# A chunked recurrence written out: keys and queries spread by DMA, no GpSimd in the loop

## The chip, the cores and the metric

The kernel runs on one core of a Trainium2 chip, in fp32 throughout. The metric is the device time of one execution, in microseconds (us); the time of a kernel is the median of its runs. Profiles show one execution: PE is TensorE (PEld its weight loads), DVE is VectorE, ACT is ScalarE, POOL is GpSimd and SP is SyncE, which issues the transfers here.

## The reference

Four blocks follow one another, each with a residual and a layer norm: a gated linear attention, a feed-forward with a router and low-rank experts, a chunked test-time-training recurrence ("ttt"), and a mixture of experts. x has 2 sequences of 1024 tokens with 512 features. The change is in the third block and in the projections ahead of it. With 16 heads of 32 features and chunks of 16 tokens:

```python
def step(S, inp):                       # S: 2 sequences x 16 heads x 32 x 32
    qi, ki, vi, ei = inp                # one chunk of 16 tokens
    kh = einsum('bchd,bhde->bche', ki, S)
    target = vi - ki
    mu = mean(kh, -1, keepdims=True)
    rstd = rsqrt(var(kh, -1, keepdims=True) + EPS)
    kh_hat = (kh - mu) * rstd
    g = w * kh_hat + b - target
    gw = g * w
    v_new = (gw - mean(gw, -1) - kh_hat * mean(gw * kh_hat, -1)) * rstd
    A = where(tri, einsum('bchd,bshd->bhcs', qi, ki), 0) * eta
    qh = einsum('bchd,bhde->bche', qi, S) - einsum('bhcs,bshe->bche', A, v_new)
    o = qi + _ln(qh, w, b)
    S = S - einsum('bchd,bche->bhde', ki * ei[..., None], v_new)
    return S, o
```

S starts at zero, and v_new has no mean over its last axis, so S and kh have none either.

## The kernel before

Each block is a stage (`gated_recurrence`, `lora_and_projections`, `ttt_recurrence`, `attention_output`, `experts`); all engines meet in a barrier between stages, and each stage takes its data from DRAM. On each engine the order is written out by hand, with semaphores.

`lora_and_projections` (L677) goes over 16 tiles of 128 tokens, two in flight: while one tile (front) is in the feed-forward, the one before it (back) is in the projections. TensorE multiplies by the split weights (`exact3`, L91 to L93) and turns the tiles (L992). Of the tile in back VectorE makes the normed keys kn (L939), the targets te = v - k (L954) and the queries q3 (L949); ScalarE copies the turned keys and queries to kT and qT (L840, L847), does the sigmoids, and splits the next x1 (`lead_x1`, L794), whose rest is VectorE's `trail_x1` (L881), which TensorE's next `ffn` waits for. GpSimd adds the bias (L767) and writes eta (L773). SP stores x2, q3, qT, kT, te and sg.

`ttt_recurrence` (L1070) has 8 rounds of ST = 8 chunks, 64 chunks in all. 128 partitions hold 2 sequences x 4 heads x 16 tokens; the 4 groups g of heads lie along the free dimension. SP loads kT and qT of a round as they are (cK, cQ, L1125), te in 8 pieces (L1133) and stores qh in two halves of 8 pieces (L1142). GpSimd makes bw = (b - te) * w and neta = -eta for half a round (L1179 to L1184), and for every chunk four multiplications with a mask (`spread`, L1166) that put the chunk's 16 keys and queries of each head on the diagonal of dense blocks KB[n] and QB[n], 64 columns for each sequence and group.

In a chunk VectorE goes from kh (in PSUM) to u = eta * v_new: s1 and xc (L1243, L1244) take off the mean, sq and s2 (L1245, L1246) sum the squares, ScalarE takes the root sd (L1221), the reciprocal rs follows (L1249), then hat, t, gw, p, r1, r2, v1, q, v2 and u (L1254 to L1271); ub (L1272) is u on the columns of its sequence, am (L1275) the masked scores. TensorE first multiplies the next chunk's keys with the state (`keys_times_state`, L1290) and this chunk's queries (L1330). When u is there, it adds cross times u to the next kh (L1336), so that kh need not wait for the new state, then updates the state (L1341, with the turned keys kb as weights) and the output (L1346). For the next chunk it makes the scores (L1295), the turned keys (L1356) and the products of its keys with those of the chunk after it (`keys_times_next`, L1299). ScalarE copies kb, cross, S and qh out of PSUM (L1208, L1213, L1218, L1225). An fp32 product on TensorE shows as two records, each with a weight load.

Of the kernel before, what the change touches and what calls it, by code (L numbers as in the profile page):

```python
# [676 lines left out]
def lora_and_projections(nc, K, bank, a):  # L677
# [25 lines left out]
    te = ph.sb2("te", [P, HG, KC, DH + 1])  # L703
    g1, g1T = ph.sb2("g1", [P, DH]), ph.sb2("g1T", [DH, P])
    qT, kT = ph.sb2("qT", [P, D]), ph.sb2("kT", [P, D])
    s = {}
    for n, per in [("x1_in", 16), ("xb", 1), ("x1T", 1), ("x1h", 1), ("x1l", 1), ("lm", 1), ("lg", 1), ("top", 1),
                   ("idx", 1), ("idf", 1), ("m1", 1), ("mask", 1), ("neg", 1), ("ex", 1), ("em", 1), ("tot", 1), ("inv", 1),
# [4 lines left out]
                   ("eta_e", 1), ("eta_1", 1), ("qe", 1), ("q_e", 1), ("q_l", 1), ("sg_e", 1), ("sg_l", 1),  # L713
                   ("stored", 16 * 6)]:
        s[n] = ph.counters_of_two(n, per)
    nx = [Norm(ph, "nx", b, 1e-5) for b in range(2)]
    consts = ph.counter("consts", 16 * 5)
    ones_made = ph.counter("ones", 1)

    with nc.Block() as block:  # L720
# [4 lines left out]
        def _(sp):  # L725
            for t, src in ((ident, K["ident"]), (base_b, a["base_b"]), (router_b, a["router_b"]), (order, K["order"]),
                           (wg2, a["Wg2"])):
# [30 lines left out]
        def _(pool):  # L758
# [16 lines left out]

            with_bias(1, 1)
            with pool.Fori(1, NT) as i:
                with_bias(0, i)
                rates(1, i)
                with_bias(1, i + 1)  # L780
                rates(0, i)
            with_bias(0, NT)
            rates(1, NT)
            rates(0, NT)

        @block.scalar
        def _(act):
# [47 lines left out]
            def turned(b, i, more):  # L835
# [4 lines left out]
                nc.scalar.copy(kT[b][:], bk[b][1][:]).then_inc(s["kT"][b].sem, 1)  # L840
# [6 lines left out]
                nc.scalar.copy(qT[b][:], bk[b][2][:]).then_inc(s["qT"][b].sem, 1)  # L847
# [29 lines left out]
        def _(dve):  # L877
# [51 lines left out]
            def keys(b, i):  # L929
# [8 lines left out]
                step("kr", b, i, nc.vector.tensor_tensor(kw[b][:, 4], kw[b][:, 3], kw[b][:, 2], ALU.mult))  # L938
                step("kn", b, i, nc.vector.tensor_tensor(heads_of(kn[b][:]), heads_of(bk[b][3][:]),  # L939
# [16 lines left out]

            def half(front, back, more=True):
# [13 lines left out]
                if front:  # L971
                    norm_apply(*front)
                if back and more:
# [96 lines left out]
def ttt_recurrence(nc, K, bank, a):  # L1070
# [4 lines left out]

    ST, NI = NCH, NT
    HALF = ST // 2
    ph = Phase(nc, "ttt")
    bS, bH, bQ, bA, bK, bC = bank[0:6]
    G = KC  # L1080
    R64 = HG * TTT
    ident = ph.sb("ident", [P, P])
    tri = ph.sb("tri", [P, R64])
    w_row, b_row, w2 = ph.sb("w_row", [P, G, DH]), ph.sb("b_row", [P, G, DH]), ph.sb("w2", [P, G, DH])
    seq, own = ph.sb("seq", [P, 2]), ph.sb("own", [P, HG])
    zero = ph.sb("zero", [P, 2 * P])
    cK, cQ = ph.sb("cK", [P, B, G, ST * TTT]), ph.sb("cQ", [P, B, G, ST * TTT])
    te = ph.sb("te", [P, ST, G, DH + 1])
    bw = ph.sb("bw", [P, ST, G, DH])
    neta = ph.sb("neta", [P, ST, G])  # L1090
    KB = [ph.sb(f"KB{r}", [P, G, B, HG, TTT]) for r in range(ST)]
    QB = [ph.sb(f"QB{r}", [P, G, B, HG, TTT]) for r in range(ST)]
    S = ph.sb("S", [P, G, B, DH])
    kb = ph.sb("kb", [P, G, P])
    am = ph.sb("am", [P, G, R64])
    u = ph.sb("u", [P, G, DH])
    ub = ph.sb("ub", [P, G, B, DH])
    cross = ph.sb("cross", [P, G, P])
    qh = ph.sb("qh", [R64, ST, B, G, DH])
    c1, c2, c3, c4, c5, c6 = (ph.sb(f"c{k}", [P, G, DH]) for k in range(6))  # L1100
    eps = ph.sb("eps", [P, 1])
    m = ph.sb("m", [P, 8, G])
    re = ph.sb("re", [P, G])
    s = {n: ph.counter(n, per) for n, per in
         [("cK", 16 * 4), ("te", 16 * 8), ("bw1", 2), ("bw", 2), ("neta", 2), ("blocks", ST), ("S", ST), ("KH", ST), ("QS", ST),
          ("A", ST), ("KT", ST), ("kb", ST), ("am", ST), ("s1", ST), ("xc", ST), ("sq", ST), ("s2", ST), ("sd", ST), ("rs", ST),
          ("re", ST), ("xw", ST), ("hat", ST), ("t", ST), ("gw", ST), ("r1", ST), ("p", ST), ("r2", ST), ("v1", ST), ("q", ST),
          ("v2", ST), ("u", ST), ("ub", ST), ("KK", ST), ("cross", ST), ("KS", ST), ("SU", ST), ("AU", ST), ("qh", ST), ("stored0", 16 * 8), ("stored1", 16 * 8)]}
    consts = ph.counter("consts", 16 * 6)
    zeroed = ph.counter("zeroed", 2)  # L1110
    w2_made = ph.counter("w2", 1)
    s0_made = ph.counter("s0", 1)

    with nc.Block() as block:
        @block.sync
        def _(sp):
            for t, src in ((ident, K["ident"]), (tri, K["tri"]), (w_row, a["ln_w"]), (b_row, a["ln_b"]), (seq, K["seq"]),
                           (own, K["own"])):
                sp.dma_start(t[:] if len(t.shape) < 3 else t[:].rearrange("p g d -> p (g d)"), src).then_inc(consts.sem, 16)

            def load(i):
                sp.wait_ge(s["blocks"].sem, s["blocks"].last(i))
                for b in range(B):
                    for dst, name in ((cK, "kT"), (cQ, "qT")):
                        sp.dma_start(dst[:, b].rearrange("p g t -> p (g t)"), a[name][bass.ds((i * 2 + (b - 2)) * P, P), :]).then_inc(s["cK"].sem, 16)  # L1125
                sp.wait_ge(s["bw"].sem, s["bw"].last(i))
                sp.wait_ge(s["neta"].sem, s["neta"].last(i))
                for b in range(B):
                    for j in range(HG):
                        rows = a["te"][bass.ds((i * 2 + (b - 2)) * P, P), :]  # L1130
                        src = rows.rearrange("(c t) (j e) -> j t c e", t=TTT, j=HG)[j]
                        r = b * R64 + j * TTT
                        sp.dma_start(te[r:r + TTT].rearrange("t c g e -> t c (g e)"), src).then_inc(s["te"].sem, 16)  # L1133

            def store(i):

                for f in range(2):
                    sp.wait_ge(s["qh"].sem, s["qh"].part(i, (f + 1) * HALF))
                    for b in range(B):
                        for j in range(HG):  # L1140
                            rows = a["qh"][bass.ds((i * 2 + (b - 2)) * P + f * HALF * TTT, HALF * TTT), :]
                            sp.dma_start(rows.rearrange("(c t) (j e) -> j t c e", t=TTT, j=HG)[j],  # L1142
                                         qh[j * TTT:(j + 1) * TTT, f * HALF:(f + 1) * HALF, b].rearrange("t c g e -> t c (g e)")).then_inc(s[f"stored{f}"].sem, 16)

            load(1)
            with sp.Fori(2, NI + 1) as i:
                load(i)
                store(i - 1)
            store(NI)
            for f in range(2):  # L1150
                sp.wait_ge(s[f"stored{f}"].sem, s[f"stored{f}"].now(NI))

        @block.gpsimd
        def _(pool):
            ph.credit(pool)
            nc.gpsimd.memset(zero[:], 0.0).then_inc(zeroed.sem, 1)
            nc.gpsimd.memset(cross[:], 0.0).then_inc(zeroed.sem, 1)
            pool.wait_ge(zeroed.sem, zeroed.now(1))
            pool.wait_ge(consts.sem, consts.now(1))

            def spread(n):

                for b in range(B):
                    for src, dst in ((cK, KB[n]), (cQ, QB[n])):
                        shape = [P, G, HG, TTT]
                        last = nc.gpsimd.tensor_tensor(  # L1166
                            dst[:, :, b], src[:, b, :, n * TTT:(n + 1) * TTT].unsqueeze(2).to_broadcast(shape),
                            own[:].unsqueeze(1).unsqueeze(3).to_broadcast(shape), ALU.mult)
                last.then_inc(s["blocks"].sem, 1)

            with pool.Fori(1, NI + 1) as i:
                pool.wait_ge(s["te"].sem, s["te"].now(i))
                pool.wait_ge(s["cK"].sem, s["cK"].now(i))
                for f in range(2):

                    pool.wait_ge(s["re"].sem, s["re"].part(i, (f + 1) * HALF - ST))
                    pool.wait_ge(s["gw"].sem, s["gw"].part(i, (f + 1) * HALF - ST))
                    c = slice(f * HALF, (f + 1) * HALF)
                    nc.gpsimd.tensor_tensor(bw[:, c], b_row[:].unsqueeze(1).to_broadcast([P, HALF, G, DH]), te[:, c, :, 0:DH],  # L1179
                                            ALU.subtract).then_inc(s["bw1"].sem, 1)  # L1180
                    nc.gpsimd.tensor_tensor(neta[:, c], zero[:, 0:HALF * G].rearrange("p (c g) -> p c g", g=G), te[:, c, :, DH],
# [1220 lines left out]
```

## Time and profile before

| | us |
|---|---|
| median of 3 runs | 2978.57 (2972.7 to 2980.86) |
| the profiled execution | 2973.48 |
| its span | 2971.7 |
| TensorE busy, of the span | 2421.9 |
| VectorE | 1761.9 |
| ScalarE | 1064.2 |
| GpSimd | 1176.6 |

Busy times are sums over stages with different limits, and a busy TensorE is not TensorE at its peak, as its products overlap. The span starts with the first instruction; the rest of the execution's time lies around it. Times in rows are from the span's start.

### The profile page before, as it was taken

What the parts mean: (1) busy time and instruction counts of PE and PEld (TensorE: products, weight loads), DVE (VectorE), ACT (ScalarE), POOL (GpSimd) and SP (SyncE); (2) the same over time, 40 slices, a digit from 0 to 9 for tenths busy, and PEclk for the clock granted to TensorE, in tenths of its full rate; (3) what the DMA queues carried; (4) which work ended last, traced back from release to release, by engine and by line L of the source; (5) the groups of instructions that cost most, each with busy time, mean ns of one, the idle gap of its engine ahead of it and who ended that gap; (6) DMA issues with size and microseconds to landing.
All of it is one profiled execution on the core that took longest, in us unless ns stands there. A gap on an engine that the chain in (4) does not pass through costs nothing. (4 is left out here: it accounts for less than half of the span.)

```text
span 2971.7 us, 49606 instructions
## 1 busy us (share of the span) xinstructions
PE 2421.9 (81%) x17848; PEld 2103.4 (71%) x17848; DVE 1761.9 (59%) x3708; ACT 1064.2 (36%) x2039; POOL 1176.6 (40%) x1072
## 2 busy tenths in 40 slices
PE   8999984998957999994444489869999999999950
PEld 6888863777747888884332367659999989999940
DVE  4555554444428888885666375245655565566558
ACT  3222212333322333332222311135555555555533
POOL 3444440000024353441222005756656666666631
PEclk9999986888868889887656699979999999999975
DMA  2000102222221211112232500033233552333137
GB/s 96 33 33 33 33 19 96 94 77 74 78 82 30 50 31 30 31 29 68 90 100 95 186 11 1 1 106 134 75 132 133 192 195 87 113 130 124 57 127 289
DMA packets 119655, 252.29 MB, mean 85 GB/s; under 512 B 34089, under 2 KB 52521, under 8 KB 113037
## 3 DMA queue, kind: packets, MB, share of 16 engines
q1 hardware_dynamic: 71421, 131.10, 13.5%
q0 software_dynamic: 44480, 115.41, 11.6%
q10 hardware_dynamic: 3680, 4.82, 0.5%
q8 instruction: 45, 0.74, 0.1%
q14 instruction: 29, 0.24, 0.0%
HBM read 275.47 MB, written 81.10 MB: 120 GB/s over the span
## 5 line engine op out<-in xcount | busy, mean ns | idle before, releaser
L91 PE MATMUL bank<-routed_xh,routed_guh 128*128 128x256 f32 (+1 forms) x1536 | 437.1, 285 | 27.9 <-DVE routed_xl L2104 27.9
L92 PE MATMUL bank<-routed_xh,routed_gul 128*128 128x256 f32 (+1 forms) x1536 | 436.9, 284 | 0.0
L93 PE MATMUL bank<-routed_xl,routed_guh 128*128 128x256 f32 (+1 forms) x1536 | 434.5, 283 | 0.0
L2138 DVE TENSOR_TENSOR routed_gul<-routed_guf,routed_guh 128x2816 fp32r<-128x2816 f32 x64 | 198.0, 3093 | 248.5 <-ACT routed_guh L2081 248.5
L91 PEld LDWEIGHTS bank<-routed_xh,routed_guh 128*128 128x128 f32 (+1 forms) x1536 | 279.9, 182 | 35.9 <-issue 33.5
L2022 POOL DMA_INDIRECT routed_x<-mid_x,routed_xi x132 | 274.2, 2077 | 56.0 <-issue 53.3
L93 PEld LDWEIGHTS bank<-routed_xl,routed_guh 128*128 128x128 f32 (+1 forms) x1536 | 281.6, 183 | 0.0
L92 PEld LDWEIGHTS bank<-routed_xh,routed_gul 128*128 128x128 f32 (+1 forms) x1536 | 279.7, 182 | 2.1
L2031 POOL DMA_INDIRECT mid_y<-routed_y,routed_yi x132 | 138.7, 1051 | 246.0 <-ACT routed_y L2097 223.4
L1818 POOL DMA_INDIRECT mid_slots<-moe_pair,moe_slot x96 | 99.4, 1035 | 206.6 <-DVE moe_slot L1745 177.6
L2081 ACT CAST routed_guh<-routed_guf 128x2816 fp32r<-128x2816 f32 x64 | 163.5, 2554 | 33.2 <-DMA routed_guf<-in_GU,routed_wi 30.8
L2091 ACT CAST routed_ih<-routed_sil 128x256 fp32r<-128x256 f32 (+1 forms) x192 | 78.0, 406 | 240.2 <-DVE routed_sil L2143 240.2
L91 PE MATMUL bank<-routed_dnh,routed_ih 128*128 128x512 f32 (+1 forms) x384 | 157.0, 409 | 0.0
L92 PE MATMUL bank<-routed_dnh,routed_il 128*128 128x512 f32 (+1 forms) x384 | 151.0, 393 | 0.0
L93 PE MATMUL bank<-routed_dnl,routed_ih 128*128 128x512 f32 (+1 forms) x384 | 150.4, 392 | 0.0
L773 POOL TENSOR_TENSOR ffn_te<-ffn_kw 128x16 f32<-128x16 f32 x16 | 3.5, 219 | 345.0 <-DVE ffn_kw L946 345.0
L339 POOL TENSOR_TENSOR gla_kvm<-gla_kvm,gla_Sh 128x512 f32<-128x512 f32 x64 | 87.2, 1363 | 101.0 <-DVE gla_kvm L481 97.2
L1179 POOL TENSOR_TENSOR ttt_bw<-ttt_b_row,ttt_te 128x512 f32<-128x512 f32 x16 | 19.6, 1222 | 250.2 <-DVE ttt_c L1257 241.9
L2149 DVE TENSOR_TENSOR routed_il<-routed_sil,routed_ih 128x256 fp32r<-128x256 f32 (+1 forms) x192 | 82.8, 431 | 60.4 <-ACT routed_ih L2091 60.4
L2146 DVE TENSOR_TENSOR routed_dnl<-routed_dnf,routed_dnh 128x1536 fp32r<-128x1536 f32 x64 | 112.2, 1752 | 3.8 <-ACT routed_dnh L2089 3.8
L1336 PE MATMUL bank<-ttt_u,ttt_cross 128*128 128x32 f32 x512 | 74.6, 292 | 45.8 <-DVE ttt_u L1271 45.8
L1218 ACT COPY ttt_S<-bank 128x256 f32<-128x256 f32 x64 | 23.8, 372 | 236.7 <-PE bank L1341 236.7
(468 smaller groups left out, 6699.7 us busy)
## 6 DMA issues: line engine op xcount, KB each, us to landing
last_y<-mid_y SPq DMA_DIRECT2D x16, 1536.0 KB, 9.8
mid_te<-ffn_te SPq DMA_DIRECT2D x16, 264.0 KB, 2.4
ttt_te<-mid_te SPq DMA_DIRECT2D x64, 66.0 KB, 3.7
gla_xT<-in_xT SPq DMA_DIRECT2D x16, 256.0 KB, 3.1
gla_xt<-in_x SPq DMA_DIRECT2D x16, 256.0 KB, 2.9
mid_x<-gla_x SPq DMA_DIRECT2D x16, 256.0 KB, 2.0
ffn_x<-mid_x SPq DMA_DIRECT2D x16, 256.0 KB, 3.1
mid_x<-ffn_x SPq DMA_DIRECT2D x16, 256.0 KB, 3.2
```

Source lines behind the costliest of these rows:

```text
L91: pe.matmul(out, hi(c), whi(c), start=start and c == 0, stop=False, skip_group_check=True)
L92: pe.matmul(out, lo(c), whi(c), start=False, stop=False, skip_group_check=True)
L93: last = pe.matmul(out, hi(c), wlo(c), start=False, stop=stop and c == n - 1, skip_group_check=True)
L339: nc.gpsimd.tensor_tensor(kvm[:, c], kvm[:, c], Sh[:, c], ALU.add).then_inc(s["sum"], 1)
L1818: nc.gpsimd.indirect_dma_start(a["slots"], bass.IndirectOffsetOnAxis(ap=slot6[:, n, j:j + 1], axis=0), pair[:, n, j], None).then_inc(given ...
L2022: nc.gpsimd.indirect_dma_start(x[q][:, h], None, a["x3"], bass.IndirectOffsetOnAxis(ap=xi[q][:, h:h + 1], axis=0)).then_inc(x_in[q], 16)
L2031: nc.gpsimd.indirect_dma_start(a["y"], bass.IndirectOffsetOnAxis(ap=yi[q][:, h:h + 1], axis=0), y[q][:, h], None, bounds_check=B * L * TOP ...
L2081: nc.scalar.copy(guh[q][:].rearrange("p a c n -> p (a c n)"), guf[q][:]).then_inc(s["guh"].sem, 1)
L2091: nc.scalar.copy(ih[r][0:m, c], sil[(3 * r + c) % 2][0:m]).then_inc(s["ih"].sem, 1)
L2138: nc.vector.tensor_tensor(gul[q][:].rearrange("p a c n -> p (a c n)"), guf[q][:], guh[q][:].bitcast(F32).rearrange("p a c n -> p (a c n)") ...
L2146: nc.vector.tensor_tensor(dnl[r][:].rearrange("p c n -> p (c n)"), dnf[r][:], dnh[r][:].bitcast(F32).rearrange("p c n -> p (c n)"), ALU.su ...
L2149: nc.vector.tensor_tensor(il[r][0:m, c], sil[k][0:m], ih[r][0:m, c].bitcast(F32), ALU.subtract).then_inc(s["il"].sem, 1)
```

## The change

In `lora_and_projections`:
- ScalarE writes kT and qT with the token's place in the chunk outermost and the chunk innermost (`steps_inside`), and one more copy of the keys, kk, with the head group innermost. SP stores kk too.
- te is no longer v - k alone: GpSimd makes (b - te) * w from it in two passes (`goals`), VectorE the mean over a head (`means`), and GpSimd takes that off (`centred`). So bw comes centred from DRAM.

In `ttt_recurrence`:
- All 64 chunks are written out, without loops. GpSimd only zeroes buffers at the start.
- KQ[f] holds the blocks of 8 chunks of keys and queries, two of them in turn; the zeros are written once, and 8 transfers put the keys and queries on the diagonals. Its order within a partition is sequence, place of head, token, group, chunk (`[P, 2, B, HG, TTT, G, ST]`), so a chunk's 64 columns for TensorE stand 32 elements apart. The weights of the state update come likewise from kk (columns 4 elements apart); the transposes, their copy out of PSUM and the buffers KB, QB and kb go.
- kh isn't centred: s1 and xc go, and ScalarE makes the squares from PSUM (`deviation`); r1 and v1 come ahead of the root, on kh * w * w.
- The products cross times u and am times u, the keys times the next keys and the queries times the state are made for each sequence on its own 64 partitions and columns. The output is stored from 128 partitions, once a round.
- kh has two banks (`bH[n % 2]`), and te, kk and qh two buffers.

```diff
@@ lora_and_projections
+    def steps_inside(v):
+        return v.rearrange("p (t g n) -> p g n t", t=TTT, g=KC)
...
+            def goals(b, i):
+                pool.wait_ge(s["te"][b].sem, s["te"][b].now(i))
+                body = te[b][:, :, :, 0:DH]
+                nc.gpsimd.tensor_tensor(body, b_all[:].rearrange("p (j g d) -> p j g d", j=HG, g=KC), body, ALU.subtract).then_inc(s["tb"][b].sem, 1)
+                pool.wait_ge(s["tb"][b].sem, s["tb"][b].now(i))
+                nc.gpsimd.tensor_tensor(body, body, w_all[:].rearrange("p (j g d) -> p j g d", j=HG, g=KC), ALU.mult).then_inc(s["tw"][b].sem, 1)
...
-                nc.scalar.copy(kT[b][:], bk[b][1][:]).then_inc(s["kT"][b].sem, 1)
+                nc.scalar.copy(steps_inside(kT[b][:]), steps_outside(bk[b][1][:])).then_inc(s["kT"][b].sem, 1)
+                nc.scalar.copy(kk[b][:].rearrange("p (j d g) -> p g j d", j=HG, d=DH), by_chunk(kn[b][:])).then_inc(s["kk"][b].sem, 1)
                 if more:
                     lead_x1(b, i + 1)
...
                 if front:
                     norm_apply(*front)
+                if back:
+                    means(*back)
                 if back and more:
                     trail_x1(back[0], back[1] + 1)
@@ ttt_recurrence
+    KQ = ph.sb2("KQ", [P, 2, B, HG, TTT, G, ST])
+    kk = ph.sb2("kk", [P, ST, HG, DH, G])
...
+    def keys(n, g, b):
+        f, r = place(n)
+        return KQ[f][:, 0, b, :, :, g, r].rearrange("p j t -> p (j t)")
...
+                sp.wait_ge(cleared[f], 2)
+                if i >= 2:
+                    sp.wait_ge(s["QS"], ST * (i - 1))
+                    sp.wait_ge(s["KK"], ST * (i - 1))
+                for k, name in enumerate(("kT", "qT")):
+                    src = rows(name, i).rearrange("(b j d) c -> j d b c", b=B, j=HG)
+                    for j in range(HG):
+                        dst = KQ[f][j * DH:(j + 1) * DH, k, :, j].rearrange("d b t g n -> d b (t g n)")
+                        sp.dma_start(dst, src[j]).then_inc(in_KQ[f], 16)
...
+            def deviation(n):
+                act.wait_ge(s["KH"], n + 1)
+                if n:
+                    act.wait_ge(s["r2"], n)
+                nc.scalar.activation(c2[:].rearrange("p g e -> p (g e)"), bH[n % 2][:, 0:P], ACT.Square).then_inc(s["sq"], 1)
+                act.wait_ge(s["s2"], n + 1)
+                nc.scalar.activation(m[:, 2], m[:, 1], ACT.Sqrt, scale=1.0 / DH, bias=eps[:, 0:1]).then_inc(s["sd"], 1)
...
+            for n in range(STEPS):
+                f, r = place(n)
+                kh = bH[n % 2][:, 0:P].rearrange("p (g e) -> p g e", g=G)
+                dve.wait_ge(s["sq"], n + 1)
+                nc.vector.tensor_reduce(m[:, 1], c2[:], AX, ALU.add).then_inc(s["s2"], 1)
+                nc.vector.tensor_tensor(c3[:], kh, w2[:], ALU.mult).then_inc(s["xw"], 1)
...
+            def keys_times(out, n, other, made):
+                for g in range(G):
+                    for b in range(B):
+                        last = pe.matmul(out[half(b), g * R64:(g + 1) * R64], keys(n, g, b), other(g, b),
+                                         start=True, stop=True, skip_group_check=True)
+                last.then_inc(s[made], 1)
...
+            for n in range(STEPS):
+                f, r = place(n)
+                pe.wait_ge(s["S"], n + 1)
+                if n + 1 < STEPS:
+                    keys_times_state(n + 1).then_inc(s["KS"], 1)
+                if n:
+                    pe.wait_ge(s["qh"], n)
+                queries_times_state(n)
+                pe.wait_ge(s["u"], n + 1)
+                if n + 1 < STEPS:
+                    pe.wait_ge(s["cross"], n + 1)
                     for g in range(G):
                         for b in range(B):
+                            last = pe.matmul(bH[(n + 1) % 2][half(b), g * DH:(g + 1) * DH], cross[half(b), g, :], u[half(b), g, :],
+                                             start=False, stop=True, skip_group_check=True)
+                    last.then_inc(s["KH"], 1)
+                    pe.wait_ge(s["ub"], n + 1)
                     for g in range(G):
+                        last = pe.matmul(bS[:, g * B * DH:(g + 1) * B * DH], kk[f][:, r, :, :, g].rearrange("p j d -> p (j d)"),
+                                         ub[:, g].rearrange("p b e -> p (b e)"), start=False, stop=False, skip_group_check=True)
+                    last.then_inc(s["SU"], 1)
+                pe.wait_ge(s["am"], n + 1)
...
+                last.then_inc(s["AU"], 1)
+                if n + 1 < STEPS:
+                    prepare(n + 1)
```

## Rows read from the trace of the kernel before

**Rows 1.** L1271; windows: length, busy PE, PEld, DVE, ACT, POOL, clock, DMA, GB/s.

```profile
L1271 DVE TENSOR_TENSOR ttt_u<-ttt_c,ttt_re x64: 291/292/586, 903.8 to 1365.8; 128x128 f32<-128x128 f32 x64
...
904.00:1366.00 462.00, 427.95 (x5288) 405.40 (x5289) 384.87 (x1198) 143.88 (x378) 183.73 (x274) 0.88 0.14 32
1336.00:1366.00 30.00, 30.00 (x424) 28.52 (x423) 25.02 (x96) 11.45 (x30) 0.00 (x0) 1.00 0.05 9
```

**Rows 2.** Timeline of one chunk, weight loads: start us, us, engine, line, tiles, shape.

```profile
1001.07 0.97 PEld L1336 LDWEIGHTS bank<-ttt_u,ttt_cross 128*128 128x128 f32 x8
...
1001.96 0.97 PEld L1341 LDWEIGHTS bank<-ttt_ub,ttt_kb 128*128 128x128 f32 x8
...
1003.00 0.54 PEld L1346 LDWEIGHTS bank<-ttt_ub,ttt_am 128*64 128x64 f32 x8
...
1003.40 0.60 PEld L1295 LDWEIGHTS bank<-ttt_QB,ttt_KB 128*64 128x64 f32 x16
...
1004.07 0.42 PEld L1356 LDWEIGHTS bank<-ttt_ident,ttt_KB 128*128 128x128 f32 x4
...
1004.46 0.97 PEld L1299 LDWEIGHTS bank<-ttt_KB 128*128 128x128 f32 x8
...
1005.55 0.55 PEld L1290 LDWEIGHTS bank<-ttt_S,ttt_KB 128*64 128x64 f32 x16
...
1006.01 1.01 PEld L1330 LDWEIGHTS bank<-ttt_S,ttt_QB 128*64 128x64 f32 x16
...
1007.07 0.97 PEld L1336 LDWEIGHTS bank<-ttt_u,ttt_cross 128*128 128x128 f32 x8
```

**Rows 3.** The same timeline, VectorE's chain and ScalarE's root.

```profile
1002.19 0.29 DVE L1243 TENSOR_REDUCE ttt_m<-bank 128x4 f32<-128x128 f32 x1 [0.58 <-PE bank L1336]
...
1003.16 0.29 DVE L1246 TENSOR_REDUCE ttt_m<-ttt_c 128x4 f32<-128x128 f32 x1
...
1003.48 0.30 ACT L1221 ACTIVATE ttt_m<-ttt_m,ttt_eps 128x4 f32<-128x4 f32 x1
...
1003.81 0.18 DVE L1249 RECIPROCAL ttt_m<-ttt_m 128x4 f32<-128x4 f32 x1
...
1004.10 0.28 DVE L1254 TENSOR_TENSOR ttt_c<-ttt_c,ttt_m 128x128 f32<-128x128 f32 x1
...
1004.30 0.28 DVE L1256 TENSOR_TENSOR ttt_c<-ttt_c,ttt_m 128x128 f32<-128x128 f32 x1
...
1006.52 0.29 DVE L1271 TENSOR_TENSOR ttt_u<-ttt_c,ttt_re 128x128 f32<-128x128 f32 x1
```

**Rows 4.** Timeline a chunk later, VectorE beside GpSimd.

```profile
1012.49 1.30 POOL L1184 TENSOR_TENSOR ttt_bw<-ttt_bw,ttt_w_row 128x512 f32<-128x512 f32 x1
1012.70 1.24 DVE L1267 SCALAR_TENSOR_TENSOR ttt_c<-ttt_c 128x128 f32<-128x128 f32 x1
```

**Rows 5.** Lines L1656 (dense), L1712 (64 bytes apart), L1356 (dense), L1980 (8 bytes apart).

```profile
1727.21 4.43 DVE L1656 TENSOR_TENSOR moe_c<-moe_c,moe_low 128x4096 f32<-128x4096 f32 x1
...
1769.60 7.36 DVE L1712 TENSOR_TENSOR moe_c<-moe_each,moe_low 128x4096 f32<-128x4096 f32 x1
...
L1356 PEld LDWEIGHTS bank<-ttt_ident,ttt_KB x256: 137/142/230, 909.7 to 1369.6; 128*128 128x128 f32 x128
...
L1980 PEld LDWEIGHTS bank<-moe_ident,moe_table x4: 197/220/223, 1936.7 to 1937.1; 66*128 66x128 f32 x4
```

**Rows 6.** A VectorE fill, the issue of eight te loads, and their time to landing.

```profile
L2113 DVE MEMSET routed_zero<- x1: 1338/1338/1338, 1943.3 to 1943.3; 128x1536 f32 x1
...
869.46 3.68 SPq L1133 DMA_DIRECT2D ttt_te<-mid_te  x8
...
ttt_te<-mid_te SPq DMA_DIRECT2D x64, 66.0 KB, 3.7
```

**Rows 7.** Timeline of the projections, end of a half: trail_x1 and the turn of x2.

```profile
676.56 0.69 DVE L881 TENSOR_TENSOR ffn_xl<-bank,ffn_xh 128x512 fp32r<-128x512 f32 x1
...
678.39 1.06 PE L992 MATMUL bank<-ffn_ident,ffn_x 128*128 128x128 f32 x4
```

More of the change, by code:

```diff
@@ L1086, in ttt_recurrence @@
+    w_row, w2 = ph.sb("w_row", [P, G, DH]), ph.sb("w2", [P, G, DH])
     zero = ph.sb("zero", [P, 2 * P])
[L1087 to L1092, printed above, removed]
-    S = ph.sb("S", [P, G, B, DH])
-    kb = ph.sb("kb", [P, G, P])
@@ L1135, in store @@
[L1135 to L1143, printed above, removed]
+                        r = slice(b * R64 + j * TTT, b * R64 + (j + 1) * TTT)
@@ L1145, in _ @@
+                        sp.dma_start(dst[j], qh[i % 2][r].rearrange("t n g e -> t n (g e)")).then_inc(qh_out[i % 2], 16)
+            load(0)
             load(1)
[L1146 to L1149, printed above, removed]
+            for i in range(NI):
+                store(i)
+                if i + 2 < NI:
+                    load(i + 2)
             for f in range(2):
-                sp.wait_ge(s[f"stored{f}"].sem, s[f"stored{f}"].now(NI))
+                sp.wait_ge(qh_out[f], 16 * 8 * NI // 2)
@@ L1153, in _ @@
         @block.gpsimd
         def _(pool):
[L1155 to L1181, printed above, removed]
-                                            ALU.subtract).then_inc(s["neta"].sem, 1)
-                    pool.wait_ge(s["bw1"].sem, s["bw1"].part(i, f + 1))
-                    nc.gpsimd.tensor_tensor(bw[:, c], bw[:, c], w_row[:].unsqueeze(1).to_broadcast([P, HALF, G, DH]),
-                                            ALU.mult).then_inc(s["bw"].sem, 1)
-                    for n in range(f * HALF, (f + 1) * HALF):
-                        pool.wait_ge(s["QS"].sem, s["QS"].part(i, n + 1 - ST))
-                        spread(n)
@@ L1191, in _ @@
-            for n in range(2):
-                pool.wait_ge(s["QS"].sem, s["QS"].part(NI + 1, n + 1 - ST))
-                spread(n)
+            nc.gpsimd.memset(zero[:], 0.0).then_inc(s["zero"], 1)
+            nc.gpsimd.memset(kk[0][:], 0.0).then_inc(cleared[0], 1)
+            nc.gpsimd.memset(KQ[1][:], 0.0).then_inc(cleared[1], 1)
+            nc.gpsimd.memset(kk[1][:], 0.0).then_inc(cleared[1], 1)
         @block.scalar
         def _(act):
-            act.wait_ge(consts.sem, consts.now(1))
@@ L1280, in _, with half @@
         @block.tensor
         def _(pe):
-            pe.wait_ge(consts.sem, consts.now(1))
-            pe.wait_ge(zeroed.sem, zeroed.now(1))
-            pe.matmul(bS[:, 0:2 * P], zero[:, 0:P], zero[:], start=True, stop=False, skip_group_check=True).then_inc(s0_made.sem, 1)
+            def half(b):
+                return slice(b * R64, (b + 1) * R64)
             def keys_times_state(n):
@@ new lines, in prepare @@
+            def prepare(n):
+                keys_times(bA, n, lambda g, b: queries(n, g, b), "A")
+                if n + 1 < STEPS:
+                    if place(n + 1)[1] == 0:
+                        pe.wait_ge(in_KQ[place(n + 1)[0]], 16 * 8 * ((n + 1) // (2 * ST) + 1))
+                    keys_times(bC, n, lambda g, b: keys(n + 1, g, b), "KK")
+            pe.wait_ge(s["zero"], 1)
+            pe.matmul(bS[:, 0:2 * P], zero[:, 0:P], zero[:], start=True, stop=False, skip_group_check=True).then_inc(s["s0"], 1)
```

327 lines of the change are left out of this document (147 added, 180 removed), and 2 rows, old and new, of the table s.

## The prediction

> **What bounds the kernel now.** The page's slices come first: they show a run of stages with limits of their own, so the recurrence over 64 chunks is read by itself. The group of the line that makes u, once per chunk, gives its pace [rows 1]: first u at 903.8, last at 1365.8, so 63 steps in 462.0 us, 7.33 us each. In that stretch GpSimd works 183.7 us and the granted clock is 0.88 of full; in the last 30 us, where GpSimd does nothing, TensorE is busy all 30.00 us at clock 1.00 and does its five steps in 6.0 us each [rows 1]. So 84 us of the 462 are disturbance, and the rest is a step of 6.0 us.
>
> The timeline of such a clean step tells which engine sets it [rows 2, 3]. TensorE's weight loads, from start to start: cross 0.89 (1001.07 to 1001.96), state update 1.04, output update 0.40, scores 0.67, transposes 0.39, keys times next 1.09, keys times state 0.46, queries times state 1.06: 6.00 with no hole. VectorE's chain is a little shorter: first reduce at 1002.19, u ends at 1006.81, 4.62 us; from there to the next first reduce TensorE's cross takes 1.11 (1001.07 to 1002.19, its wait included), and about 0.06 lie between. That is 5.79. **TensorE binds by 0.2 us, VectorE stands just behind it.** The disturbance is seen in a VectorE instruction of usually 0.29 us that takes 1.24 us beside a GpSimd instruction of 1.30 [rows 4].
>
> **The change, part by part.**
>
> *GpSimd leaves the recurrence.* The four spreads per chunk and the bw/neta work go, so the 84 us of disturbance above a 6.0 step go with them, as far as the slowed steps are GpSimd's doing or the clock's after it. What is next late is the step itself, so I cost that.
>
> *VectorE's chain.* s1, xc and sq leave its head: from 1002.19 to 1003.16 that is 0.97 us. A Square on ScalarE takes their place: I take 0.30, the Sqrt's duration [rows 3], plus 0.07 of handing over. Of two VectorE instructions that depend on each other the second starts 0.32 after the first, of independent ones 0.20 after (1003.16 to 1003.48 on to ScalarE, 1004.10 to 1004.30) [rows 3]. Written out by that: s2 at 0, xw 0.20, r1 0.52, v1 0.84 (these hide the Sqrt, which used to end at 0.65), reciprocal 1.04, t 1.25, hat 1.45, gw 1.65, re 1.85, p 1.97, r2 2.29, q 2.61, v2 2.93, u 3.25, done 3.54. Add 0.06, a cross of 0.66 (16 small matmul records, each pair on its own half, taken as keys times state with its tail), 0.04, the Square 0.30: **4.6 us a step** where VectorE binds.
>
> *TensorE's work.* The four transposes go (0.39). Queries times state now alternates between the two halves as keys times state does: 1.06 becomes 0.46. Cross and output update become eight 64x64 products each: taken as 0.46 each, for 0.89 and 0.40. Keys times next becomes eight products of the scores' form: 0.67 for 1.09. With operands read as before the sum is 0.46+0.46+0.46+1.04+0.46+0.67+0.67 = **4.22 us**, under VectorE's 4.6.
>
> *The step innermost.* But keys and queries are no longer dense. One chunk's 64 columns now stand 128 bytes apart (4 groups times 8 steps, fp32), as weights of four of the product groups and as moving data of two of these; the kk weights of the state update stand 16 bytes apart. The trace of before has TensorE reading with a step only once, 8 bytes, at low clock: 220 ns a load, no more than the up to 230 of dense loads of 128 columns at low clock [rows 5]; so a small step costs nothing seen, and it says nothing of 128 bytes. The nearest row with a wide step is VectorE's: 4096 elements, one operand 64 bytes apart, take 7.36 us where the dense instruction takes 4.43, a ratio of 1.66, or 1.80 ns an element [rows 5]. So the bounds: below, nothing (4.22, VectorE binds at 4.6); above, every strided column costs 1.80 ns and the halves don't overlap: a load of 64 columns 115 ns, 64 of these loads 7.37, eight kk loads of 128 columns 1.84, and 0.92 that stay dense: 10.1 us. Between them: the ratio 1.66 on the strided groups, with the halves still overlapping as now: 0.77+0.77+1.12+1.12, the kk loads between 1.04 and 1.73, 0.92 dense: 5.7 to 6.4. The 1.80 ns with overlapping halves gives 7.37/2+1.84+0.92 = 6.4, the same place. I take **6.1**, as VectorE's row is the nearest and the overlap of halves is seen today (0.46 for keys times state against 1.06 for queries times state, the same shapes). TensorE then binds without holes, which in [rows 1] went with clock 1.00.
>
> The Trainium skill has a rule that speaks against this layout: SBUF — State Buffer, section "Door 1: The DMA port swizzle", says that an access which goes to another 16-byte line each time pays a penalty, which for fp32 begins beyond a step of four elements. By it the step is more than 4.22 us of TensorE work, though it gives no size; the VectorE row agrees with it (1.66 times), and no row here shows it on TensorE.
>
> *Its start.* The first u is at 903.8 now. VectorE must zero 8192 columns: at 1338 ns for 1536 [rows 6] that is 7.1 us, beside GpSimd's smaller fill; from about 869 this ends at 876. Then SP issues 24 loads where it had 12; eight te loads took 3.68, 0.46 each [rows 6], so the last is out at 887, lands 3.7 later [rows 6] at 891, and six dependent VectorE instructions on, u is done at 893: 11 us earlier. If transfers with these patterns land twice as late the gain is smaller; I take 9, bounds 0 and 11. Later loads have eight steps, some 37 us or more, for 32 issues of 0.46, 15 us: hidden. The stores of qh go out after eight steps instead of four, the same eight issues behind the last one: nothing.
>
> *The projections stage pays.* Per tile GpSimd gets three passes of 512 columns, VectorE a reduce, ScalarE one more copy (kk) and two that write with a step; SP one more store, behind a wait for kk and ahead of te and sg, and the whole is queued ahead of the next tile's store. ScalarE's additions stand ahead of the split of x1 (lead_x1), VectorE's wait for GpSimd (tw) stands ahead of trail_x1, and TensorE needs that result behind the turn of x2. Now trail_x1 ends at 677.25 and the turn of x2 starts at 678.39 and has some 0.4 to go [rows 7]: 1.5 us of cover. The additions, each priced as the 0.69 of a VectorE pass [rows 7], up to 1.15 if a step costs the ratio, are 0.7 to 2.1 on ScalarE, beside 0.9 on VectorE. Mostly covered: 0 to 16 us over 16 tiles, I take 4. Two more constant loads are in it.
>
> **The sum**, against the profiled execution (2973.5; the median of the runs is 2978.6, 0.17% above): 63 x 6.1 = 384 for 462, -78; start -9; projections +4: 2890.5. The median was 5 above, so **2895**. Its own range: 5.5 to 6.9 a step (346 or 435 for the 63) with the other bounds, 2850 to 2970.
>
> **Rivals.**
> - *Wide steps cost TensorE nothing.* VectorE's chain binds at 4.6: 63 x 4.6 = 290, -172; 2796, with the median's 5, 2801. For it: the 8-byte row, and that fp32 loads run slowly as they are (64 columns in the 66 ns of queries times state). Against: the VectorE row. TensorE would then have 0.4 us of holes per step; if the clock stayed at today's 0.88, 25 us more.
> - *The wide steps cost 1.80 ns a column and halves no longer overlap* (slower than before): 10.1 a step, +176, less 9, plus 4: 3145, 3150 with the 5. Place: weight loads of keys and queries. It decides from a step of 7.4 us on, that is from 61 ns per strided load of 64 columns where 29 is paid now. For it: 64 dense columns in 29 ns are four columns in 1.8 ns, and 1.80 ns is VectorE's price of one strided element; so both could be fetching four neighbours at that pace, and one where the others aren't wanted. Against: nothing shows that both engines are limited alike.
> - *The change doesn't rid VectorE of GpSimd, it moves it*: 48 passes now run beside VectorE in the projections. If each delays TensorE by 0.95 (1.24 less 0.29 [rows 4]), that is +46: with 6.1 a step some 2937. Against: TensorE's cover there and few two-input VectorE instructions on its path.
>
> **How the numbers follow.** Forecast 0.45, free steps 0.28, unoverlapped steps 0.20, moved contention 0.07. The likeliest is 2895. To leave out no more than 2 in 10 the range has to reach the free case and part of the slow one; as the slow price is a bound worked out from a row, I go to it: 2790 to 3150. A measurement of this kernel tells about 0.3% (9 us) from no change. Faster: 0.42 of the forecast's 0.45 (steps under 7.3), 0.28, 0.05: 0.75. Within: 0.03. Slower: 0.22.
>
> **What would show it.** In the profile after: u to u, first of all. If 4.6, with Square behind cross and VectorE without holes: free steps. If 5.5 to 6.5 with TensorE full: weight loads of keys at half a step read 1.3 to 2 times as long from start to start (45 to 60 ns where 29). If 7.5 or more: about 110 ns, and I am wrong on the overlap. VectorE's instructions in the recurrence should all be 0.28 to 0.30. The first u should end near 893 and the projections stage be no more than 16 us longer. A granted clock well under 1.00 in the recurrence, or holes of TensorE that end with its own instruction issue (the loops are written out now), would be a cause that I have priced at nothing.

## The result: slower by 0.95%

The changed kernel takes 3001.37 us (median of 9 runs), the kernel before 2975.19 beside it: a ratio of 1.0095, with a 95% interval of 1.0078 to 1.0111. The forecast was 2895, faster; the time lies inside the wide range, but outside the likeliest case's own, 2850 to 2970.

The profiled execution of after took 3002.98 us, its span 3001.2, 29.5 longer than before. First the line that makes u, and one window with the recurrence, with the columns of [rows 1]:

```profile
L1282 DVE TENSOR_TENSOR ttt_u<-ttt_c,ttt_re x64: 291/294/297, 891.7 to 1391.0; 128x128 f32<-128x128 f32 x64
...
892.00:1391.00 499.00, 498.94 (x6500) 483.27 (x6502) 260.14 (x1008) 99.94 (x314) 0.00 (x0) 0.68 0.23 37
```

Against [rows 1]: the first u comes 12.1 us earlier (891.7 for 903.8), the 63 steps take 499.3 for 462.0, 37.3 more, and from the last u to the end there are 4.3 more (1610.2 for 1605.9), nearly all in stages that the change doesn't touch; there the other changed kernels below lie between 1602.1 and 1609.9, so these 4.3 can be scatter. Together +29.5. A step is 7.93 us for 7.33. GpSimd is at 0.00 and VectorE's work fell from 384.87 to 260.14, as meant. But TensorE is now busy for 498.94 of 499.00 us, **without a hole, and yet at a granted clock of 0.68**, where it was 0.88.

A step in the timeline of weight loads (start, us, line, tiles, shape); the line numbers are of after: L1299 keys times state, L1306 queries times state, L1344 cross, L1349 state update, L1355 output update, L1313 scores and keys times next.

```profile
1009.86 1.06 PEld L1299 LDWEIGHTS bank<-ttt_S,ttt_KQ 128*64 128x64 f32 x16
1010.81 1.10 PEld L1306 LDWEIGHTS bank<-ttt_S,ttt_KQ 128*64 128x64 f32 x16
1011.95 0.54 PEld L1344 LDWEIGHTS bank<-ttt_u,ttt_cross 64*64 64x64 f32 x16
1012.54 1.94 PEld L1349 LDWEIGHTS bank<-ttt_ub,ttt_kk 128*128 128x128 f32 x8
1014.60 0.93 PEld L1355 LDWEIGHTS bank<-ttt_u,ttt_am 64*64 64x64 f32 x16
1015.59 2.41 PEld L1313 LDWEIGHTS bank<-ttt_KQ 128*64 128x64 f32 x32
1017.91 1.06 PEld L1299 LDWEIGHTS bank<-ttt_S,ttt_KQ 128*64 128x64 f32 x16
```

```profile
1010.00:1012.00 2.00, 2.00 (x38) 1.96 (x34) 0.00 (x0) 0.37 (x1) 0.00 (x0) 1.00 0.00 0
1018.00:1020.00 2.00, 2.00 (x38) 1.94 (x35) 0.00 (x0) 0.37 (x1) 0.00 (x0) 0.50 0.85 137
```

The two keys-times-state groups, 1009.86 and 1017.91, ran at clock 1.00 and 0.50 (the two windows, of after again) and took 1.06 both times. **The loads with a step don't go by the clock.** Over all 63 steps the medians from start to start, where the clock was full and where it was low, are 0.99 and 0.99 for keys times state, 1.14 and 1.14 for queries times state, 2.01 and 2.06 for the state update; only the two dense groups, cross and output update, take 0.58 and 1.00. Scores and keys times next take 2.31 at the low clock and never ran wholly at the full one here; in e2_kk_dense, below, they take 2.29 at full clock.

VectorE waits: its first reduce follows a hole of 3.46 us that ends with ScalarE's Square, for which ScalarE, too, waits (2.08 us, for cross on TensorE, until 1004.80). VectorE's instructions run undisturbed, as forecast: the 64 that make u take 291 to 297 ns.

```profile
1005.11 0.29 DVE L1251 TENSOR_REDUCE ttt_m<-ttt_c 128x4 f32<-128x128 f32 x1 [3.46 <-ACT ttt_c L1207]
```

### The profile page after: what moved, and what is told of

The parts are those of the page before. It is cut to its first block and busy times, and to the rows that moved or that the text cites. A ratio compares the mean times of both kernels' runs of the same rounds, so it can differ in the third digit from the quotient of the medians.

```text
span 3001.2 us, 50606 instructions
## 1 busy us (share of the span) xinstructions
PE 2490.6 (83%) x19044; PEld 2181.3 (73%) x19044; DVE 1653.8 (55%) x3547; ACT 1044.9 (35%) x1988; POOL 1045.8 (35%) x810
## 5 line engine op out<-in xcount | busy, mean ns | idle before, releaser
L2021 POOL DMA_INDIRECT routed_x<-mid_x,routed_xi x132 | 280.4, 2124 | 55.6 <-issue 53.1
L1313 PE MATMUL bank<-ttt_KQ 128*64 128x64 f32 x2032 | 163.9, 338 | 0.0
L1313 PEld LDWEIGHTS bank<-ttt_KQ 128*64 128x64 f32 x2032 | 151.0, 240 | 4.0 <-issue 0.2
L1251 DVE TENSOR_REDUCE ttt_m<-ttt_c 128x4 f32<-128x128 f32 x64 | 18.3, 286 | 217.3 <-ACT ttt_c L1207 217.3
L1349 PE MATMUL bank<-ttt_ub,ttt_kk 128*128 128x64 f32 x504 | 132.9, 419 | 0.0
L1349 PEld LDWEIGHTS bank<-ttt_ub,ttt_kk 128*128 128x128 f32 x504 | 122.3, 327 | 2.8
```

The costliest lines, as they stand in the source:

```text
L1313: last = pe.matmul(out[half(b), g * R64:(g + 1) * R64], keys(n, g, b), other(g, b), start=True, stop=True, skip_group_check=True)
L1349: last = pe.matmul(bS[:, g * B * DH:(g + 1) * B * DH], kk[f][:, r, :, :, g].rearrange("p j d -> p (j d)"), ub[:, g].rearrange("p b e -> p ...
L2021: nc.gpsimd.indirect_dma_start(x[q][:, h], None, a["x3"], bass.IndirectOffsetOnAxis(ap=xi[q][:, h:h + 1], axis=0)).then_inc(x_in[q], 16)
```

## The experiments

Theory A: a column that TensorE reads with a step has a price of its own, whatever the clock. Theory B: the low clock is the cause and comes from the new order of the work. Theory C: instruction fetch of the written-out loops, or the transfers. Steps are (last u - first u)/63 of one profile each; the clock comes from a window over the recurrence. Ratios are to the kernel before as it ran beside each (medians 2966.5 to 2975.2).

| kernel | step us | clock | time us | ratio to before (95%) |
|---|---|---|---|---|
| after | 7.93 | 0.68 | 3001.4 | 1.0095 (1.0078 to 1.0111) |
| e1_read_dense | 5.32 | 0.86 | 2835.7 | 0.9551 (0.9507 to 0.9595) |
| e2_kk_dense | 6.62 | 0.99 | 2913.3 | one run |
| e3_kq_dense | 6.83 | 0.68 | 2925.9 | one run |
| e4_kq_steps | 6.08 | 0.87 | 2888.7 | one run |
| e5_kk_steps | 7.44 | 0.80 | 2966.7 | one run |
| e6_moving_only | 5.22 | 0.99 | 2825.5 | one run |
| b1_still (an edit of before) | 6.52 | 0.96 | 2920.9 | one run |
| f4_su_halves | 6.81 | 0.93 | 2926.2 | 0.9847 (0.9819 to 0.9875) |
| f2_kk_pairs | 6.71 | 0.96 | 2917.4 | 0.9832 (0.9804 to 0.9859) |
| f1_pairs | 5.62 | 0.80 | 2841.3 | 0.9563 (0.9534 to 0.9592) |
| f5_pairs_halves | 5.33 | 0.79 | 2831.8 | 0.9525 (0.9493 to 0.9557) |
| f3_filler | 5.01 | 0.98 | 2814.7 | 0.9461 (0.9429 to 0.9493) |

**Dense reading, all, and one part each.** The views on KQ (here) and kk (alike, 128 columns of the 4096) are replaced; nothing else changes:

```diff
+    def columns(n, g, b, which, step):
+        f, r = place(n)
+        q = g * ST + r
+        flat = KQ[f][:, which, b].rearrange("p j t g n -> p (j t g n)")
+        return flat.rearrange("p (a c s) -> p a c s", c=R64, s=step)[:, q // step, :, q % step]
...
-        return KQ[f][:, 0, b, :, :, g, r].rearrange("p j t -> p (j t)")
+        return columns(n, g, b, 0, 1)
```

e1_read_dense. 

> The changed kernel, but TensorE reads keys, queries and kk as 64 or 128 neighbouring columns of the same buffers instead of columns 128 or 16 bytes apart. Transfers, order and waits are unchanged; the products are made of the wrong columns, so u, S and qh are not the reference's. Theory A (the reading with a step costs, about 2 ns a column whatever the clock): the groups fall to about 0.46+0.46+1.34+1.04+0.46+0.46 = 4.2 us at full clock, VectorE's chain binds at 4.6 to 5.2 a step, 63 steps take 290 to 330 us for 499, and the kernel takes 2790 to 2840 us. Theory B (the low granted clock is the cause, and it comes from the new order of TensorE's work, not from the steps): the clock stays near 0.68, dense groups take 1.4 to 1.8 times as long, 6 to 7.5 us a step, 2880 to 2975. Theory C (instruction fetch of the written-out loops or the transfers hold TensorE): 7.9 a step, 3000.

e2_kk_dense. 

> The changed kernel, but only the weights of the state update (kk) are read as 128 neighbouring columns; keys and queries keep their step of 128 bytes. Wrong columns of kk, so S is not the reference's. Theory A: the state update falls from 2.04 to 1.04 at full clock or 1.7 at the low one; TensorE still binds, so the step falls by 0.3 to 1.0, to 6.9 to 7.6 us, the kernel to 2940 to 2985. Theory B and C: 7.9 a step.

e3_kq_dense. 

> The changed kernel, but only keys and queries are read as 64 neighbouring columns; kk keeps its step of 16 bytes. Wrong columns of keys and queries. Theory A: keys times state 0.46 for 0.98, queries 0.46 for 1.14, scores and keys times next 1.34 for 2.25, all at full clock; TensorE about 5.3 us, the step 5.2 to 6.0, the kernel 2830 to 2885. Theory B: the clock stays at 0.68 and the step at 6.5 to 7.9. Theory C: 7.9.

With everything dense the step falls from 7.93 to 5.32, at the same transfers and the same written-out loops: C is out. It is a little over the 4.6 to 5.2 expected; the clock is 0.86. The whole recurrence of e2_kk_dense and of e3_kq_dense, with the columns as above:

```profile
892.70:1309.80 417.10, 416.77 (x6520) 404.66 (x6520) 260.23 (x1010) 99.87 (x314) 0.00 (x0) 0.99 0.27 45
891.90:1322.00 430.10, 430.01 (x6518) 415.30 (x6520) 259.98 (x1009) 99.54 (x314) 0.00 (x0) 0.68 0.27 43
```

With kk alone dense the step is 6.62 and the clock 0.99; there keys times state still takes 0.99, queries 1.16, scores and keys times next 2.29. So A holds at full clock, and B as the sole cause is out: B left 7.9 for e2. A's own number, 6.9 to 7.6, was missed too, on the good side, as the clock rose to 0.99. With keys and queries alone dense the step is 6.83, where A had 5.2 to 6.0 and B 6.5 to 7.9: the clock stays at 0.68 and makes the dense groups that it falls on dear (keys times state 0.85 for 0.47). So both are at work: the price of the step, and a low clock that comes with the strided kk. What the clock costs in after is worked out below.

**The price by the step.** One step for each round of 8 chunks, `step` as in the diff.

e4_kq_steps. 

> The changed kernel with kk read densely and keys and queries read with another step in each round of 8 chunks: 128, 64, 32, 16, 8, 4, 128, 4 bytes. Wrong columns in the rounds that are not of 128 bytes. It gives the price of a load of 64 columns for each step and whether the clock follows the step. Theory A: the loads of keys times state (62 ns at 128 bytes) fall toward 29 ns where neighbouring columns share a fetch, in the rounds of 8 and 4 bytes at the latest; 64 and 32 bytes cost what 128 costs; the clock rises where the loads get short. Theory B: loads go by the clock alone, not by the step: the same in all rounds.

e5_kk_steps. 

> The changed kernel with keys and queries read at their step of 128 bytes, and the kk weights of the state update read with another step in each round of 8 chunks: 16, 4, 8, 32, 64, 128, 16, 4 bytes (wrong columns of kk in the rounds that are not of 16). With dense kk and this step of keys the clock was 1.00 in the whole recurrence; with the 16-byte step and dense keys 0.69. Theory A1 (a load of 128 columns 16 or more bytes apart takes twice its time, and it is this load that brings the clock down): the state update is 1.04 us and the clock 1.00 in the rounds of 4 and 8 bytes; 2.0 us and 0.6 to 0.8 in the rounds of 16 to 128 bytes; step 6.6 in the former, 7.9 in the latter, 2955 to 2965 us in all. Rival A2 (the price grows with the step): 128 bytes dearer than 16, step over 9 there. Rival B2 (the clock goes by something else, such as the time since the stage began): no tie between the clock and the step of kk.

Medians from start to start, per load:

| step, bytes | 4 | 8 | 16 | 32 | 64 | 128 |
|---|---|---|---|---|---|---|
| keys times state, 64 columns, ns | 29 | 31 | 60 | 61 | 56 | 62 |
| state update, 128 columns, ns | 129 | 135 | 251 to 258 | 256 | 241 | 235 |

It is a cliff, not a slope: 8 bytes are as good as free, 16 cost the full price, about twice the dense load, and more bytes cost no more. So the price is as A1 has it, and A2 is out. Windows of e5_kk_steps, one for each round, with the columns as above (steps of 16, 4, 8, 32, 64, 128, 16, 4 bytes):

```profile
888.43:954.19 65.76, 65.75 (x832) 63.70 (x832) 33.78 (x130) 12.70 (x40) 0.00 (x0) 0.65 0.21 27
954.19:1007.13 52.94, 52.94 (x835) 51.42 (x833) 33.05 (x128) 12.73 (x40) 0.00 (x0) 1.00 0.29 54
1007.13:1060.25 53.12, 53.12 (x835) 51.60 (x833) 33.06 (x128) 12.72 (x40) 0.00 (x0) 1.00 0.30 50
1060.25:1124.10 63.85, 63.85 (x834) 61.98 (x832) 33.10 (x128) 12.72 (x40) 0.00 (x0) 0.71 0.24 45
1124.10:1188.13 64.03, 64.03 (x835) 61.98 (x833) 33.03 (x128) 12.69 (x40) 0.00 (x0) 0.65 0.19 41
1188.13:1249.85 61.72, 61.72 (x835) 59.97 (x833) 33.05 (x128) 12.72 (x40) 0.00 (x0) 0.72 0.24 47
1249.85:1312.45 62.60, 62.60 (x835) 60.91 (x833) 33.06 (x128) 12.71 (x40) 0.00 (x0) 0.78 0.30 44
1312.45:1352.22 39.77, 39.77 (x626) 38.63 (x624) 24.78 (x96) 9.55 (x30) 0.00 (x0) 1.00 0.03 6
```

TensorE is busy all the time in each of them, but the clock (third column from the end) is 1.00 where kk is 4 or 8 bytes apart and 0.65 to 0.78 elsewhere: B2 is out. kk isn't the only way to a low clock, though, as A1 had it: in e4_kq_steps, with kk dense and TensorE nearly full, the round with keys 32 bytes apart ran at 0.77, that with 128 at 1.00 (windows of the two rounds):

```profile
997.21:1051.89 54.68, 54.68 (x834) 52.80 (x833) 33.03 (x128) 12.69 (x40) 0.00 (x0) 0.77 0.33 49
1190.77:1241.51 50.74, 50.13 (x834) 48.55 (x832) 32.31 (x127) 12.71 (x40) 0.00 (x0) 1.00 0.26 48
```

What brings the clock down under a busy TensorE stays open: no run here separates the strided loads from the work that TensorE gets done beside them.

The Trainium skill (SBUF — State Buffer, "Door 1: The DMA port swizzle") wants two hits on a 16-byte line and names four fp32 as the step that is free; the runs agree with the first (two columns share a line at 8 bytes) and not with the second (16 bytes pay in full).

**Moving data.** All weights dense, `other(g, b)` with its step:

e6_moving_only. 

> The changed kernel with all weights read densely (keys, queries and kk as neighbouring columns, so the products are of wrong columns), while the moving data of the scores and of keys times next keep their step of 128 bytes. It tells whether moving data with a step cost TensorE too. The 32 loads of scores and keys times next take 2.29 us with both strided and 0.93 with both dense; keys times state, with only its weights strided, takes 62 ns a load, which would make 1.98 for 32. Theory A (weights cost, and the rest, about 0.3, is the moving data): 0.93 to 1.25. Rival (either side alone makes the price): 1.9 to 2.3. The step 4.9 to 5.5 in the first case and 5.5 to 6.2 in the second, 2835 to 2890 us.

```profile
1102.00 1.91 PEld L1325 LDWEIGHTS bank<-ttt_KQ 128*64 128x64 f32 x32
1103.86 0.65 PEld L1311 LDWEIGHTS bank<-ttt_S,ttt_KQ 128*64 128x64 f32 x16
```

Its scores and keys times next take 1.86 (median 1.84), where both sides dense make 0.93 and both strided 2.29. The rival holds, nearly (1.9 to 2.3 expected): moving data with a step cost by themselves about what weights would (32 loads at the 62 ns of keys times state make 1.98, an estimate). The step of 5.22 is below the 5.5 to 6.2 expected with it.

**Halves.** One edit to after, the layout unchanged:

```diff
-                        last = pe.matmul(bS[:, g * B * DH:(g + 1) * B * DH], kk[f][:, r, :, :, g].rearrange("p j d -> p (j d)"),
+                        for h in range(2):
+                            last = pe.matmul(bS[half(h), g * B * DH:(g + 1) * B * DH], kk[f][:, r, 2 * h:2 * h + 2, :, g].rearrange("p j d -> p (j d)"),
```

f4_su_halves. 

> The changed kernel with nothing else than this: each product of the state update is cut into two of 64 columns of kk, which go to separate halves of the columns of TensorE; kk keeps its step of 16 bytes, keys and queries theirs of 128. Strided loads of 64 columns on alternate halves take 62 ns in keys times state, of 128 columns 252. Theory A (two strided loads on separate halves run at the same time): the state update takes 16 x 62 to 16 x 66 ns, 1.0 to 1.1 us for 2.04, the step falls to 6.6 to 6.9, 415 to 435 us, 2912 to 2935 us, and the clock rises if it is the long strided load that brings it down. Rival (a strided column costs 2 ns wherever it goes): 2.0 us and 7.9 a step, 3000.

The state update falls from 2.04 to 1.11 us with the same 16-byte step, and the clock rises to 0.93: strided loads on separate halves of the columns do run at the same time. These lines turn 0.95% slower into 1.5% faster than before.

**GpSimd's share in before.**

b1_still. 

> The kernel before, but GpSimd spreads keys and queries only once, for the 8 chunks of the first round; later rounds use the same blocks, and a product of 128 x 4 elements stands in for each chunk's four spreads (bw and neta stay). Wrong keys and queries from the second round on. It tests the 84 us of disturbance that the prediction put down to GpSimd. If they are GpSimd's doing: 6.0 to 6.4 us a step, 63 steps in 378 to 403 us for 462, 2890 to 2915 us. If they come from elsewhere (the clock by itself, loops, transfers): 7.2 to 7.4 a step, 2960 to 2975 us.

It took 2920.9 us (one run); u goes from 903.6 to 1314.5, 6.52 a step, at clock 0.96. So 51 of the 84 us were the spreads, and the 6.0 to 6.4 expected were missed by the rest, 33 us. The trace of b1_still tells where they lie. GpSimd still works 48.6 us there, most of it bw, and the 14 steps in which it makes bw take 7.45 for 6.00, as two VectorE instructions of usually 0.29 us run beside it and take 0.78 and 1.24. The second of them:

```profile
974.98 1.31 POOL L1187 TENSOR_TENSOR ttt_bw<-ttt_bw,ttt_w_row 128x512 f32<-128x512 f32 x1
975.20 1.24 DVE L1270 SCALAR_TENSOR_TENSOR ttt_c<-ttt_c 128x128 f32<-128x128 f32 x1
```

That is 20 us. The other 13 lie in ten steps of 7.0 to 7.4, each right behind one whose clock had fallen to 0.71 to 0.75.

**A layout that keeps both.** Two chunks, instead of eight and the groups, innermost, so that the columns are 8 bytes apart; f2_kk_pairs changes only kk, f1_pairs KQ too:

```diff
-    KQ = ph.sb2("KQ", [P, 2, B, HG, TTT, G, ST])
-    kk = ph.sb2("kk", [P, ST, HG, DH, G])
+    KQ = ph.sb2("KQ", [P, 2, B, G, ST // 2, HG, TTT, 2])
+    kk = ph.sb2("kk", [P, ST, 2, HG, DH, 2])
```

f2_kk_pairs. 

> The changed kernel with kk alone in the order with two groups innermost (8 bytes apart, pieces of 256 bytes in the transfers); keys and queries keep their step of 128 bytes. Theory A: as in the run that read kk densely, clock 1.00 and 6.6 us a step, 417 us for the 63; the start 0 to 5 us later; 2910 to 2925 us. Theory B (the low clock is the cause and comes from elsewhere): 7.9 a step, 3000.

f1_pairs. 

> The changed kernel with another order in the buffers: in KQ two chunks instead of eight, and no group, stand inside the token, so a chunk's 64 columns are 8 bytes apart; kk likewise with two groups innermost, 8 bytes. The transfers then write pieces of 128 bytes (KQ) and 256 bytes (kk) for 2 KB, in 16 transfers each for a round. Theory A (8 bytes cost nothing; VectorE binds): step 4.9 to 5.4 as with everything dense, 63 steps 310 to 340 us, the start some 5 us later, 2825 to 2850 us. Rival (the small pieces: 8192 a round for KQ and 2048 for kk at about 0.06 us each on 16 engines are 38 us, close to 8 steps of 5 us; if they cost more, the transfers bind): 6 to 9 a step in all rounds after the second, 2890 to 3080 us, with TensorE waiting for KQ once a round.

Both go as theory A has it, but f1's 63 steps take 354.3 us for the 310 to 340 expected. f2 reads the right columns and still has about the step and the clock of e2 (6.71 for 6.62, 0.96 for 0.99), so the wrong columns of the runs above aren't what made them fast. The steps of f1 are 4.87 at full clock, VectorE's chain; but TensorE now has holes, and in some stretches the clock drops and the step is 5.76 or 7.45. The small pieces are hidden behind the steps: in a stretch of 340 us of f1 90336 packets took 30.5% of 16 engines, 0.018 us each, not the 0.06 feared.

**The holes filled.** f3_filler adds to f1_pairs two products on constants after queries times state:

```diff
+                for _ in range(2):
+                    pe.matmul(bank[6][:, 0:R64], w_row[:].rearrange("p g d -> p (g d)"), tri[:], start=True, stop=True, skip_group_check=True)
                 pe.wait_ge(s["u"], n + 1)
```

f3_filler. 

> The kernel with pairs innermost (its step is 4.87 where the clock is full, but 5.75 or 7.45 where it falls) with two products more per chunk, whose result nothing uses, in the hole of 0.6 us that TensorE has ahead of u: 128 constant weights and 64 columns each, four loads of some 130 ns, 0.5 us. Theory A (the hole lets the clock fall): granted clock near 1.00 in the recurrence, steps 4.9 to 5.0, 63 steps 305 to 318 us for 350, 2795 to 2815 us. Rival (the clock falls for another reason, and the products only lengthen TensorE's path where it is low, by 0.9): 5.6 to 6.1 a step, 2840 to 2875.

f5_pairs_halves. 

> The kernel with pairs innermost, and the state update cut into halves as well: 16 loads of 29 to 33 ns, some 0.5 us for 1.08. TensorE then has 3.6 us of work in a step of 4.87. If the clock falls with TensorE's holes (theory A of the run with more products), it is lower here than the 0.86 of the kernel with pairs, the steps at low clock are some 6.5 for 7.45, VectorE binds the others: 5.0 to 5.7 a step, 2815 to 2850 us, no clear gain for the work taken away. If it doesn't: 4.87 throughout, 2800.

A stretch of f1_pairs at low clock; then the whole recurrence of f3_filler:

```profile
1020.00:1040.00 20.00, 20.00 (x288) 19.20 (x287) 11.99 (x47) 4.41 (x14) 0.00 (x0) 0.50 0.06 9
```

```profile
894.30:1209.80 315.50, 310.18 (x6772) 293.56 (x6772) 260.32 (x1009) 99.42 (x314) 0.00 (x0) 0.98 0.35 63
```

With useless work in the hole, 58 of the 63 steps are 4.87 to 4.90 and the clock is 0.98: the 63 steps take 315.5 us for 354.3 in the profiles, the medians differ by 27 (the profiled run of f1 was its longest). So in f1 the clock falls for want of work in the holes. A hole isn't needed for it, as after has none. With work taken away instead (f5), the clock is 0.79 for f1's 0.80, hardly lower, so that half of the expectation isn't shown; VectorE still binds at full clock (4.87), the steps at low clock take 6.60 for 7.45, and the times of f1 and f5 don't differ clearly. f3_filler is the fastest kernel here, 5.4% under before. Its first two steps still take 8.1 and 8.2 us, as the first state update waits 3.65 us for kk, whose transfers are issued last.

## Why the prediction was wrong

**The step that failed is the size of strided reading**, the 6.1 us. At full clock the terms came out as: keys and queries times state 0.99 and 1.14, forecast 0.77 each; scores and keys times next 2.29 (from e2), forecast 2.24; state update 2.01, forecast some 1.4; cross and output update 0.58 each, forecast 0.46. That is 7.59 for 6.1. Four choices are in it.
- The ratio was VectorE's 1.66 [rows 5]; TensorE's is 1.9 to 2.1 where the weights alone have a step.
- kk, 16 bytes apart, was put midway between free and 1.66, on the strength of the 8-byte row [rows 5]. That row was right for 8 bytes and says nothing of 16, where the full price begins. This is the largest part, 0.6 us.
- Small dense products of 64 rows were sized by those of 128 rows.
- Scores and keys times next came out right by luck: dense they take 0.93 (e1), where 1.34 was put, and with both sides strided 2.5 times that, where 1.66 was put.

The overlap of halves, on which the forecast preferred 6.1 to 10.1, held: 62 ns a load of 64 columns, not the 110 that were to come with a step of 7.5 or more. So the sign set for a failed overlap came for another reason. The rival without overlap had the direction right and the step about as wrong as the forecast (10.1 and 6.1 for 7.93). Its "four neighbours a fetch" falls with the table: at 8 bytes, with two of four wanted, the load was free, and at 16, with one wanted, it took twice the dense time and not four times.

**The clock was the unpriced cause**, as the prediction says of itself: a busy TensorE was taken to mean 1.00, as in [rows 1]. After has 498.94 of 499.00 busy at 0.68. The clock adds some 7.93 - 7.59 = 0.34 a step, 21 us, on cross and output update above all. Without it, after would be at 63 x 0.26 - 12.1 + 4.3 = some 8.5 us over before (an estimate from these rows, no run has it), about no change: the strides eat the gain, the clock makes the loss measurable. What brings it down is open, as said above.

**What held.** The start: first u at 891.7 (893 worked out, of which the sum used 9 us for the 12.1 measured); the fill of 8192 columns took 6.89 us (7.1). The projections pay 0.5 us, not 4: the recurrence's first transfer is issued at 865.00 for 864.54, so GpSimd's passes and ScalarE's strided copies are covered, and the rival of moved contention is out. VectorE's chain is 4.87 at full clock (f1) for 4.6; from the first reduce to u it is 3.51 in after for 3.25, with t, p and u each starting 0.07 to 0.10 later than sized. TensorE without strides: 0.47+0.60+1.04+0.59+0.59+0.93 = 4.22 (e1, queries from e6). The sum is the forecast's, by luck: queries, cross and output update are 0.4 dearer together than sized, scores and keys times next 0.41 cheaper. Free steps would have made 2836 (e1); the rival said 2801, and 25 more if the clock went down with the holes, as it did. The 84 us of disturbance: 51 shown as the spreads' doing, 20 more lie in steps beside the bw passes, 13 behind a fall of the clock.

## What to carry to other kernels

Before a layout is turned so that transfers get long runs, look at the distance between neighbouring columns that TensorE will read, weights and moving data alike: 8 bytes were free here, 16 doubled the load. One order can serve both: with only two of the inner index inside the columns, as in f1_pairs, the columns are 8 bytes apart, and the shorter pieces of the transfers, 128 and 256 bytes, stayed hidden. And a TensorE that is busy in the profile isn't one at full clock: read the granted clock with it, and price a dense group at both levels.

## What the runs showed of the hardware

- Strided fp32 weight loads take the same time at clock 1.00 and 0.50 (0.99 and 0.99 us for 16), dense ones don't (0.47 and 0.85, in e1).
- Two strided loads on separate halves of the columns overlap: 2.04 us for 8 loads of 128 columns, 1.11 for 16 of 64.
- Two useless products per chunk made a kernel faster by 27 us (2841.3 to 2814.7), as the granted clock was 0.98 with them for 0.80.
- The packets of f1's transfers, mostly of 128 and 256 bytes, took 0.018 us of an engine each.
- A VectorE instruction of usually 0.29 us took 0.78 and 1.24 us beside GpSimd's passes of 512 columns (b1_still).
